# Linear-attention denominators from f16 halves, with the attention steps of an image placed three projections later

### Which function is being tuned?

```python
def layer0(x):                       # inside x + layer0(group_norm(x))
    qkv = conv1x1(x, w_qkv)
    agg = grouped1x1(depthwise5x5(qkv, w_dw), w_pw)
    q, k, v = split(concat([qkv, agg]))          # per head of 8 channels
    q = relu(q); k = relu(k); v = pad(v, (0, 1), 1.0)
    kv = einsum('bgnd,bgne->bgde', k, v)
    out = einsum('bgnd,bgde->bgne', q, kv)
    out = out[..., :-1] / (out[..., -1:] + EPS)  # the denominators
    return conv1x1(out, w_proj)
```

### What was edited?

The denominators of the first stage are no longer float32 products of `RF` with `DF`. ScalarE writes q rounded to f16 (`RH`, two buffers), GpSimd writes what is left (`RL`, one buffer), and VectorE keeps the sums of k in two f16 halves (`DM`). `matmul_pairs` makes the three products high x high, low x high and high x low. `attend` gets two more steps in front, -2 and -1, for the first chunk's halves, and step i stands behind projection i + 3 (`LAG`). An unused f16 identity goes.

```diff
@@ -144,6 +144,9 @@
         RF = sb("RF", [128, 2, NPIX], f32)
         TV = [sb(f"TV{i}", [128, 2 * 4 * 130], f16) for i in range(2)]
         XR = [sb(f"XR{i}", [128, 2, CHUNK], f32) for i in range(2)]
+        RH = [sb(f"RH{i}", [128, 2, CHUNK], f16) for i in range(2)]
+        RL = sb("RL", [128, 2, CHUNK], f16)
+        DM = sb("DM", [128, 2, 2, 16], f16)
         zero = sb("zero", [128, 1], f32)
         A = normalised_attention_tiles(sb, 1)
         N = group_norm_tiles(sb)
@@ -162,12 +165,12 @@
         pw_at, pws_at = dw_at + 6 * 25, dw_at + 6 * 25 + 6 * D
         assert pws_at + 6 * D <= 2 * NPIX
         GN_BANK = 3
-        LINKS = 16
+        LINKS = 20
 
         wp = sb("wp", [128, 2, 256], f32)
         w_in, w_high, w_low = signal("w_in", 2, 16), signal("w_high", 1), signal("w_low", 2)
         zeroed = signal("zeroed", 6)
-        const_in, const_done = signal("const_in", 4, 16), signal("const_done", 2)
+        const_in, const_done = signal("const_in", 4, 16), signal("const_done", 1)
         taps_in, pad_zeroed, pad_chain = signal("taps_in", 2, 16), signal("pad_zeroed", 2), signal("pad_chain", 1)
         padded, pad_stored = signal("padded", 1), [signal(f"pad_stored{i}", BLK, 16) for i in range(2)]
         x_in = [signal(f"x_in{i}", 1, 16) for i in range(NCH // 2)]
@@ -186,7 +189,8 @@
         chain = signal("chain", LINKS)
         bd_ready, bd_full, bdt_done = signal("bd_ready", 2), signal("bd_full", 2), signal("bdt_done", 2)
         we_full, we_high, we_low = signal("we_full", 2), signal("we_high", 2), signal("we_low", 2)
-        df_ready = signal("df_ready", 2)
+        dm_ready = signal("dm_ready", 2)
+        rs_high, rs_low = signal("rs_high", 16), signal("rs_low", 16)
         den_full, den_read, rd_done, rx_done = (signal(n, NCH) for n in ("den_full", "den_read", "rd_done", "rx_done"))
         rb_full, qf_done = signal("rb_full", 16), signal("qf_done", 16)
         qh_done, ql_done, o_full, o_done = (signal(n, 16) for n in ("qh_done", "ql_done", "o_full", "o_done"))
@@ -212,6 +216,7 @@
 
 
         ATTEND = 2 * (NCH + 2)
+        LAG = 3
 
         def images(e, first, body, attend):
 
@@ -223,7 +228,7 @@
                     body(e, b, True, True)
             if NB > 1:
                 body(e, NB - 1, True, False)
-            for i in range(ATTEND):
+            for i in range(-2, ATTEND):
                 attend(NB - 1, i)
 
         with nc.Block() as block:
@@ -296,13 +301,13 @@
                     s = i // 2
                     if i % 2 and s >= 2:
                         store_o(b, s - 2)
-                    if i % 2 and s < NCH:
+                    if i % 2 and 0 <= s < NCH:
                         load_xr(b, s)
 
                 def body(sp, b, attends, more):
                     for i in range(3 * NCH):
-                        if attends and i < ATTEND:
-                            attend(b - 1, i)
+                        if attends and -2 <= i - LAG < ATTEND:
+                            attend(b - 1, i - LAG)
                         if more and i % 2 == 0 and i < NCH:
                             load_x(b + 1, i // 2)
                         if not attends and i % 3 == 0 and 6 <= i < 24:
@@ -339,8 +344,18 @@
                     for at in ebuf_at:
                         pool.memset(view(RF16, at, (1, BLK * 2 * EROW)), 0.0).then_inc(pad_zeroed.sem, 1)
 
+                def direct_q_low(b, n):
+
+                    pool.wait_ge(den_full.sem, den_full.at(b, n - 1))
+                    for t in range(2):
+                        pool.wait_ge(rs_high.sem, rs_high.at(b, 2 * n + t))
+                        pool.tensor_tensor(RL[:, t, :], RF[:, t, cols(n)], RH[n % 2][:, t, :], ALU.subtract)\
+                            .then_inc(rs_low.sem, 1)
+
                 def attend(b, i):
                     n = i // 2 - 1
+                    if i % 2 == 0 and i // 2 + 1 < NCH:
+                        direct_q_low(b, i // 2 + 1)
                     if i % 2 and 0 <= n < NCH:
 
                         for t in range(2):
@@ -426,6 +441,13 @@
                     act.activation(view(A["rdx"][n % 2], 0, (D, 128), (1, D)), view(A["rden"][n % 2], 0, (1, 128), (0, D)),
                                    ACT.Copy).then_inc(rx_done.sem, 1)
 
+                def direct_q_high(b, n):
+
+                    act.wait_ge(den_full.sem, den_full.at(b, n - 2))
+                    act.wait_ge(q_relu.sem, q_relu.at(b, NCH + n))
+                    for t in range(2):
+                        act.activation(RH[n % 2][:, t, :], RF[:, t, cols(n)], ACT.Copy).then_inc(rs_high.sem, 1)
+
                 def scaled_q_high(b, n):
                     act.wait_ge(o_full.sem, o_full.at(b, 2 * (n - 2) + 1))
                     for t in range(2):
@@ -442,7 +464,9 @@
 
                 def attend(b, i):
                     s = i // 2
-                    if i % 2 == 0 and s < NCH:
+                    if i % 2 == 0 and s + 1 < NCH:
+                        direct_q_high(b, s + 1)
+                    if i % 2 == 0 and 0 <= s < NCH:
                         repeat_reciprocals(b, s)
                     elif i % 2 and 1 <= s <= NCH:
                         scaled_q_high(b, s - 1)
@@ -573,8 +597,10 @@
                     link(nc.vector.reciprocal(KS[:, t, 3:4], KS[:, t, 2:3]))
                     nc.vector.scalar_tensor_tensor(A["BD"][:], kv[:, 0:128], KS[:, t, 3:4], K.mask8[:],
                                                    ALU.mult, ALU.mult).then_inc(bd_ready.sem, 1)
-                    nc.vector.tensor_scalar(DF[:, t, :], K.headsel[:], KS[:, t, 1:2], None, ALU.mult)\
-                        .then_inc(df_ready.sem, 1)
+                    link(nc.vector.tensor_scalar(DF[:, t, :], K.headsel[:], KS[:, t, 1:2], None, ALU.mult))
+                    link(nc.vector.tensor_copy(DM[:, t, 0, :], DF[:, t, :]))
+                    nc.vector.tensor_tensor(DM[:, t, 1, :], DF[:, t, :], DM[:, t, 0, :], ALU.subtract)\
+                        .then_inc(dm_ready.sem, 1)
 
                 def projection_low(b, t):
                     dve.wait_ge(we_high.sem, we_high.at(b, t))
@@ -641,7 +667,6 @@
 
                 def first(dve):
                     dve.wait_ge(const_in.sem, const_in.at(0, 3))
-                    nc.vector.tensor_copy(K.id16[:], K.id32[:]).then_inc(const_done.sem, 1)
                     nc.vector.tensor_scalar(K.gavg[:], K.mask8[:], 1.0 / D, None, ALU.mult).then_inc(const_done.sem, 1)
                     dve.wait_ge(w_in.sem, w_in.at(0, 1))
                     nc.vector.tensor_scalar(wqh[:], ws, SW, None, ALU.mult).then_inc(w_high.sem, 1)
@@ -666,7 +691,7 @@
                 def attend(b, i):
                     s = i // 2
                     if i % 2 == 0:
-                        if s < NCH:
+                        if 0 <= s < NCH:
                             reciprocals(b, s)
                         if 1 <= s <= NCH:
                             scale_q(b, s - 1)
@@ -792,19 +817,16 @@
 
                 def denominators(b, n):
                     if n == 0:
-                        pe.wait_ge(df_ready.sem, df_ready.at(b, 1))
-                        pe.wait_ge(q_relu.sem, q_relu.at(b, 15))
-
-                    if n == 0:
+                        pe.wait_ge(dm_ready.sem, dm_ready.at(b, 1))
                         pe.wait_ge(tk_low.sem, tk_low.at(b, 2 * NG - 2))
                     else:
                         pe.wait_ge(den_read.sem, den_read.at(b, n - 1))
+                    pe.wait_ge(rs_low.sem, rs_low.at(b, 2 * n + 1))
                     for p4 in range(4):
                         for t in range(2):
                             c = (p4 * 2 + t) * 16
-                            ins = nc.tensor.matmul(ps(("den", n))[:, c:c + 16],
-                                                   view(RF, t * NPIX + n * CHUNK + p4 * 128, (1, 128)), DF[:, t, :],
-                                                   start=True, stop=True)
+                            q = [v[:, t, p4 * 128:(p4 + 1) * 128] for v in (RH[n % 2], RL)]
+                            ins = matmul_pairs(nc, ps(("den", n))[:, c:c + 16], q, (DM[:, t, 0, :], DM[:, t, 1, :]), True, True)
                     ins.then_inc(den_full.sem, 1)
 
                 def spread(b, n):
@@ -840,7 +862,7 @@
                         ins.then_inc(o_full.sem, 1)
 
                 def first(pe):
-                    pe.wait_ge(const_done.sem, const_done.at(0, 1))
+                    pe.wait_ge(const_done.sem, const_done.at(0, 0))
                     pe.wait_ge(w_low.sem, w_low.at(0, 1))
                     group_mean(0, alone=True)
                     group_var(0)
@@ -869,8 +891,8 @@
                 def body(pe, b, attends, more):
                     for i in range(3 * NCH):
                         project(b, i // NCH, i % NCH)
-                        if attends and i < ATTEND:
-                            attend(b - 1, i, following=1)
+                        if attends and -2 <= i - LAG < ATTEND:
```

(2 more changed lines are left out.)

### Where does the old version spend its time?

The page is one execution under the profiler, slowest core; times in us unless marked ns, Lnnn a source line. Parts: engine busy times, 40 slices in busy tenths (PEclk is TensorE's granted clock), DMA queues, the critical chain, the costliest instruction groups (busy, mean ns, idle before and its releaser), DMA issues. The chain is left out here.

```text
span 3123.5 us, 70746 instructions
## 1 busy us (share of the span) xinstructions
PE 2877.5 (92%) x28192; PEld 1902.7 (61%) x28192; DVE 2263.3 (72%) x3459; ACT 1460.1 (47%) x2161; POOL 1364.6 (44%) x786
## 2 busy tenths in 40 slices
PE   4799999999999997899999999999868999999999
PEld 1566565666565665677777777777744445554554
DVE  7565666566665654798998989898577778877773
ACT  2546363645555443665665656566334323332230
POOL 4041422313140402876776777777345434344340
PEclk9899999999999997999999999999979999999999
DMA  5755748475666545776767676777343433343331
GB/s 194 227 189 156 231 138 253 132 222 160 197 189 190 152 156 177 169 173 162 176 163 173 158 169 165 175 163 169 101 147 97 135 121 124 115 137 129 121 115 68
DMA packets 287994, 499.00 MB, mean 160 GB/s; under 512 B 16944, under 2 KB 192176, under 8 KB 275376
## 3 DMA queue, kind: packets, MB, share of 16 engines
q1 hardware_dynamic: 287664, 494.31, 56.6%
HBM read 268.67 MB, written 225.57 MB: 158 GB/s over the span
## 5 line engine op out<-in xcount | busy, mean ns | idle before, releaser
L1793 PE MATMUL bank<-o_XQ,o_w 128*128 128x512 f16 x2304 | 516.5, 383 | 4.0 <-POOL o_XQ L1421 4.0
L1030 POOL TENSOR_TENSOR c_Xq<-c_Pq,c_Xq 128x1088 f16<-128x1088 f32 x128 | 352.3, 2772 | 153.4 <-ACT c_Xq L1051 153.4
L1030 POOL TENSOR_TENSOR c_Xv<-c_Pv,c_Xv 128x1088 f16<-128x1088 f32 x128 | 346.9, 2740 | 127.4 <-ACT c_Xv L1051 127.4
L1793 PEld LDWEIGHTS bank<-o_XQ,o_w 128*128 128x128 f16 x2304 | 224.7, 98 | 273.0 <-issue 8.3
L118 PE MATMUL bank<-d_XH,d_wqh 128*128 128x512 f16 x768 | 295.9, 385 | 32.7 <-DVE d_G L550 14.3
L355 POOL TENSOR_TENSOR d_XH<-d_X,d_zero 128x512 f16<-128x512 f32 x64 | 81.0, 1265 | 531.5 <-PE bank L120 515.1
L348 POOL TENSOR_TENSOR d_qhl<-d_qf,d_qhl 128x512 f16<-128x512 f32 x128 | 145.5, 1157 | 360.4 <-ACT d_qhl L433 360.4
L118 PE MATMUL bank<-c_W5k,c_Xk 128*128 128x128 f16 (+1 forms) x2048 | 276.5, 207 | 25.6 <-DVE c_Xk L1104 20.1
L1104 DVE TENSOR_TENSOR c_Xk<-c_Pk,c_Xk 128x1088 f16<-128x1088 f32 x128 | 295.7, 2310 | 0.1
L119 PE MATMUL bank<-d_XH,d_wql 128*128 128x512 f16 x768 | 295.7, 385 | 0.0
L120 PE MATMUL bank<-d_XL,d_wqh 128*128 128x512 f16 x768 | 295.2, 384 | 0.0
(11 more groups left out here) (182 smaller groups left out, 8154.2 us busy)
## 6 DMA issues: line engine op xcount, KB each, us to landing
grids<-d_G SPq DMA_DIRECT2D x64, 1156.0 KB, 9.4
grids<-d_G SPq DMA_DIRECT2D x16, 2312.0 KB, 10.5
c_Pk<-grids SPq DMA_DIRECT2D x32, 1156.0 KB, 8.9
c_Pv<-grids SPq DMA_DIRECT2D x32, 1156.0 KB, 8.5
c_Pq<-grids SPq DMA_DIRECT2D x32, 1156.0 KB, 10.6
d_X<-xp SPq DMA_DIRECT2D x32, 1024.0 KB, 13.4
d_XR<-xp SPq DMA_DIRECT2D x64, 512.0 KB, 4.2
x1a<-d_XR SPq DMA_DIRECT2D x64, 512.0 KB, 5.9
```

The costliest lines, as they stand in the source:

```text
L1030: pool.tensor_tensor(rows_of_blocks(kind, odd, i, 1), grid_rows(kind, odd, i), rows_of_blocks(kind, odd, i, 0), ALU.subtract).then_inc(spl ...
L1793: ins = nc.tensor.matmul(ps(("c", i))[:], w1[:, tap * 2 + kt, mt * 128:(mt + 1) * 128], view(XQ[par], kt * PADW * PADW + (8 * n + tap // 3 ...
```

### How long did it take before?

| what | value |
|---|---|
| time, median of 3 runs | 3127.64 us (3119.98 to 3133.79) |
| the profiled execution's own time | 3125.26 us |
| its span | 3123.5 us |
| granted TensorE clock, mean | 0.975 |
| TensorE busy | 2877.5 us (92%) |
| VectorE busy | 2263.3 us (72%) |
| ScalarE busy | 1460.1 us (47%) |
| GpSimd busy | 1364.6 us (44%) |

### What was predicted before the run?

TensorE was taken as the limit where the change acts. Shorter products less GpSimd waits gave 8 us over seven images, plus about 2 in the last: about 10 us less, halved for margin, 3122 us, range 3096 to 3148.

### What happened to the run time?

Change in run time: +1.2%.

The changed kernel takes 3165.76 us in the median (3162.08 to 3172.15), the kernel before 3125.51 us on the same chip. The ratio is 1.0119, with a 95% interval from 1.0099 to 1.0140: slower by 1.2%, about 37 us.

What follows compares the result with a forecast made beforehand.

Steps and rivals of the forecast that it cites:

- The saving on the products: First-stage denominators on TensorE: 24 half products take 0.64 us against 1.70, saving 1.06 a chunk, 68 us over eight images.
- The wait for GpSimd: Image start: TensorE waits about 7.3 us for GpSimd's differences, behind the input split, in each of seven images, 51 us.
- the sum: Whole kernel: product savings less GpSimd waits, 8 us over seven images and about 2 in the last, about 10 us less.
- the margin: VectorE's waits for residual loads (69.3 us, 28 times) come nearer as TensorE's step shortens; half the gain taken off.
- The rival: Seven TensorE waits lower the clock, losing 3 to 4 us an image: 3146 us; slower by over 0.5% given 0.19.
- The last image: Without projections, GpSimd's differences (4.6 us a chunk) join the chain, so the 8.5 us saving shrinks to about 2.

### Why was the prediction wrong?

The forecast was 3122 us, slightly faster than before, with a range up to 3148 us. Measured was 3165.76 us, slower by 1.2% (1.0% to 1.4%).

**Main cause.** The three projections of delay push the residual loads of the last two chunks of each image behind the store of a grid (128 channels of an image's projections, in two transfers of 1156 KB) in SyncE's queue. In the image from 606 to 710 us of the trace, the result chunk whose buffer the seventh load needs then lands after 11.2 us where 5.1 us is usual, and the load goes out at 688.96 us instead of ahead of the store; VectorE waits 7.55 and 3.48 us, TensorE 3.68 and 0.51 us behind it, and the last output runs at half the clock, which costs 2.3 us more. In the seven images that have projections of the next beside them, TensorE idles 27.8 us for this (20.6 us before the output, 7.2 us before the group mean, six waits each). With that one store issued behind the last residual load and nothing else altered, the ratio fell from 1.0119 to 0.9946: about 54 us, more than the whole loss of 37 us. What counts is where the wait falls and not its length: from 160 to 1170 us VectorE waited 63.2 us for residual loads in the kernel before, and only 6.9 us of it reached TensorE; in the changed kernel it waited 83.8 us, and 27.8 us reached TensorE. On the kernel before, the delay alone, with the old float32 denominators, made it slower by 1.0% (0.8% to 1.3%). TensorE then waited 12.9 us at this place and 19.9 us at the start of the images, where VectorE stood at the next input's load, so the delay has two costs there; in the changed kernel the one at the start lies beneath the wait for GpSimd.

**The saving on the products was right in size.** The prediction took 24 f16 products of 16 columns for 0.64 us against 1.70 us of the float32 ones. The trace shows 0.65 us, 8.4 us less for the eight chunks of an image, 59 us over seven images. As a check on the pace, the Trainium skill, "TensorE: Matmul & The Clock Gate", section "Wait — 56ns, not 53.3ns?", says that matmuls never start less than about 25 ns apart however few the columns; the rows show 27 ns (0.65 us over 24), which agrees.

**The wait for GpSimd was right.** The first two differences stand behind the split of the next image's input, and the prediction said 7.3 us of waiting in each of seven images. Measured were 50.2 us in all, 7.2 us each. With the halves kept and the delay taken out it was 77.6 us, 11.1 us each, so the delay hides 3.9 us an image, three projections of 1.3 us, as the prediction said. Products and wait nearly cancel: with the store moved out of the way, saving and GpSimd's wait both still in, the kernel took 3117.77 us against 3134.86, 17 us less. That this lies near the "about 10 us less" of the sum is in part luck, since the sum had neither the time lost to the lower clock nor the shorter waits for residual loads that come with the moved store (10.9 us of VectorE's time against 63.2 us before).

**The step that failed is the margin.** "I take off half for a thinner margin" put about 5 us on VectorE's waits for the residual's loads. The right wait was named, but it was charged to a faster TensorE and not to the delay. Nothing was read about where the loads stand in SyncE's queue against the grids' stores. The trace of the kernel before had it: the last load at 673.42, the store at 674.11, right behind. A delay of three projections moves the loads of the last two chunks across that store, and taking the store out of their way gave back about 54 us where the prediction had put 5. A second term was left at nothing in the sum, the time lost to the lower clock; it came to some 15 us over seven images at GpSimd's wait alone.

**The rival was half right.** The prediction's strongest way to the other side was that the waits for GpSimd bring down the clock, at 3 to 4 us an image. Around that wait the granted clock is 0.63 and 0.69 over 630 to 640 us; two projections with the products before them take 5.36 us (633.11 to 638.47) where two projections at full pace and one group of products make 3.2, so 2.1 us are lost there. A second loss follows the wait at the end: three products of the output take 1.28 us instead of 0.65, about 2.3 us over all twelve. The mechanism was there, at both waits, but its trigger at the end of the image was not foreseen.

**The terms added up.** As an estimate, from the waits' totals and the rows of one image: over seven images the shorter products save 59 us; the wait for GpSimd costs 50 us and the clock around it 15 us (2.1 each); the wait at the end costs 28 us and the clock behind it 14 us (2.3 each, six times); and 12 us go that TensorE had waited in the kernel before for sums with the residual (6.9 us) and for the group mean (5.4 us). That makes about 35 us more, and the seven image periods grew by 35.7 us (from the first image's transposes of averages to the last one's, 1069.2 us against 1033.5). The rows of one image stand for all seven in this sum, so the nearness is not proof of every term.

**The last image gained nothing.** The prediction gave it 2 us, as its chain would hide most of the 8.5 us; from the last transpose of averages to the end of the span it took 1953.3 us against 1952.4. Which wait took the shorter products there was not isolated.

**What stays open.** When the first two differences were moved to VectorE, only 0.6% came back (ratio 1.0060). VectorE then waited 37.9 us instead of 11.0 for the next image's input, with the reciprocals behind it in its order, for which TensorE waited 21.6 us, and for the differences themselves it waited 14.2 us. The differences on VectorE and the store behind the last residual load together gave 3110.66 us (ratio 0.9925), 0.75% better than before, about a third of the 68 us that the products save. Taking the next image's statistics three projections later on top of both did not give more (0.9942), as the wait went back to the residual loads, 79.8 us. How much of the rest an order of transfers could free, or whether the DMA engines, with a busy share of 1.00 to 1.15 from 610 to 640 us in that last kernel, are a bound of their own, is not shown. Nor was the store moved on the kernel before, with its float32 denominators and no delay; so how much of the 0.5% that the changed kernel gains over it with the store moved would come from that move alone is not shown either. TensorE's waits for sums with the residual were 6.9 us there.

### What carries over to other kernels?

When the steps of one stage are shifted against another, list for every engine and every queue what changes places, not only for the engine that the shift is meant to help: here two small loads fell behind a large store, and moving that store gave back more than the whole net loss. A wait's length on an engine off the critical path says little; what counts is how much of it reaches the engine that is the limit. Where several in-order waits lie near each other, price the removal of one by a run and not by its length in the trace, since the next one may have been running beneath it: removing a wait priced at 60 us gave back some 18 us. An engine that is idle on average (GpSimd 44%) can still be the latest at the one moment when a new piece of work needs it.

### What did the runs show of the hardware?

A transfer of 512 KB issued behind two of 1156 KB on the same queue lands after 11.2 us, and after 10.4 us in the kernel before and 10.9 us with the store moved; in another run, with the next image's input also being loaded, after 13.1 us. The median is 5.1 us. The Trainium skill, "DMA: Bandwidth & Descriptors", section "Queues, rings and completion order", says that each DMA engine consumes descriptors in ring order; the traces fit this, since moving the large transfer behind the small ones cut VectorE's wait for them from 83.8 to 10.9 us. After a TensorE wait of 3.68 us the following products ran 0.427 us apart, and over the ten microseconds in which a wait of 6.87 us ended the granted clock was 0.63 and 0.69; a wait of 1.37 us before the first projection of an image left it at 1.00.
